# Involution filters: softmax over pixels by image pairs, read from PSUM, with turning and pooling by quarters of the batch

## The chip, the cores and the metric

The kernel runs on one core of one Trainium2 chip. The metric is device time in microseconds (us); the kernel before takes 2036.44 us, the median of three runs (2029.43 to 2036.8). TensorE, VectorE, ScalarE, GpSimd and SyncE each run their own instruction stream and meet at semaphores; in profile rows they are PE (PEld for its weight loads), DVE, ACT, POOL and SP.

## The reference

Four layers, each a token mixer and a mixture of experts with eight experts, over 16 images of 128 channels and 16x16 pixels, in 32-bit floats. The change lies in the first layer's mixer, an involution whose 7x7 filters are made from the image itself:

```python
query = x.reshape(b, c, hw)
key = jnp.einsum('bchw,oc->bohw', x, K_w) + K_b[None, :, None, None]
key = key.reshape(b, kk, hw).transpose(0, 2, 1)
key = jax.nn.softmax(key, axis=1)
filters = jnp.einsum('bcn,bnk->bck', query, key).reshape(b, c, k, k)
filters = jnp.einsum('bcij,oc->boij', filters, conv0_w) + conv0_b[None, :, None, None]
...
filters = jnp.einsum('bcij,oc->boij', filters, conv1_w) + conv1_b[None, :, None, None]
```

For each image and each of the 49 taps, a softmax runs over the 256 pixels, and its weights pool the 128 channels. Between the two channel mixes stand a norm over all channels and taps, a scale and shift, and a ReLU. The 49 taps per image and channel are then a depthwise convolution of that image.

## The kernel before, in words

`metaformer` calls one function per stage. Each stage opens a block in which every engine has its own program, and a barrier of all engines parts it from the next. The stage in question is `involution_filters`; ahead of it `layer_norm` leaves the normed activations twice in SBUF (`xn_cm`, channels on partitions, and `xn_tm`, pixels on partitions), and behind it `involution` uses the taps.

Sizes: `B` = 16 images, `HW` = 256 pixels, `T` = 4096 columns, `NB` = 8 chunks of `BANK` = 512 columns (two images each, one PSUM bank each), `J` = 32 tiles of 128 pixels, `KK` = 49 taps. `key` is a 49x4096 tile, taps on partitions. In the stage before the change, in the order of the work:

- SyncE loads five weight arrays, then issues 18 fills of the DRAM array `slots` and 4 of `results` (lines 295 to 308). The weights are waited for here; the fills are waited for by GpSimd in the first mixture of experts (line 1942).
- TensorE makes the logits, one matmul per chunk into bank c (line 314), in a loop of two turns by four.
- ScalarE copies each bank to `key` and adds the bias (line 349).
- VectorE waits for all eight copies, then takes the maximum per tap and image (line 378) and subtracts it (379); ScalarE takes the exponential of the whole tile in place (352); VectorE sums (381), inverts (382) and multiplies (383).
- TensorE turns `key` in 32 transposes into banks 0 to 3 (line 320); ScalarE copies each bank of 8 to `key_tm` (355); TensorE pools, two matmuls per image into banks 4 and 5 (327); ScalarE copies the result (359).
- Then the first channel mix (331, 363), the norm's sums through a matmul with ones (386 to 399), the second mix (341) and the taps with their bias (370).

The order is written out by hand. Engines wait on counting semaphores: `key` (logits made), `maxed`, `exped`, `soft` (product done), `turned`, `key_rows`, `pooled`. `chain` is a helper: it lets an engine wait for its own last instruction before the next one that reads its result. A table of functions is loaded into ScalarE ahead of an exponential or a square root when another one was in use (ACT_TABLE_LOAD rows).

## Time and profile before

| what | value |
|---|---|
| median of three runs | 2036.44 us (2029.43 to 2036.8) |
| the profiled execution | 2036.68 us |
| its span, first to last instruction | 2034.9 us |
| busy share of the span: PE, DVE, ACT, POOL | 68%, 62%, 38%, 47% |
| mean granted TensorE clock | 0.768 |
| stretch of this stage with the rest of it | 36 to 108 us |

The busy shares are means over stages with different limits, so the stretch of this stage is read by itself, from a timeline and from tables by stretch. A timeline row gives the start, the length, the engine, the line, the operation and, in brackets, how long the engine had been idle and whose instruction ended the wait. Some DVE and ACT rows have no shape; their shape then follows from the code.

### The profile page before, as it was taken

What the parts mean: (1) busy time and instruction counts of PE and PEld (TensorE: products, weight loads), DVE (VectorE), ACT (ScalarE), POOL (GpSimd) and SP (SyncE); (2) the same over time, 40 slices, a digit from 0 to 9 for tenths busy, and PEclk for the clock granted to TensorE, in tenths of its full rate; (3) what the DMA queues carried; (4) which work ended last, traced back from release to release, by engine and by line L of the source; (5) the groups of instructions that cost most, each with busy time, mean ns of one, the idle gap of its engine ahead of it and who ended that gap; (6) DMA issues with size and microseconds to landing.
All of it is one profiled execution on the core that took longest, in us unless ns stands there. A gap on an engine that the chain in (4) does not pass through costs nothing. (4 is left out here: it accounts for less than half of the span.)

```text
span 2034.9 us, 33983 instructions
## 1 busy us (share of the span) xinstructions
PE 1380.0 (68%) x8944; PEld 1006.0 (49%) x8945; DVE 1261.9 (62%) x2819; ACT 783.1 (38%) x1795; POOL 946.7 (47%) x797
## 2 busy tenths in 40 slices
PE   4479846995185566666665429835699456999993
PEld 2368735895132011111113318824699425898992
DVE  4479974233976999999996652358433485422334
ACT  2279722442155444444443313322233134544441
POOL 1010037753010699999993563507475301743551
PEclk7589956998585577766776659955799767899996
DMA  3700032224001334444443102151232303111224
GB/s 135 328 2 2 1 117 78 85 63 105 5 10 18 88 104 102 103 103 103 103 103 113 37 16 67 53 166 49 61 87 63 101 1 122 49 51 40 70 63 124
DMA packets 131467, 157.25 MB, mean 77 GB/s; under 512 B 19658, under 2 KB 96047, under 8 KB 130784
## 3 DMA queue, kind: packets, MB, share of 16 engines
q1 hardware_dynamic: 113968, 125.57, 22.3%
q0 software_dynamic: 17408, 30.60, 4.6%
q8 instruction: 40, 0.66, 0.1%
q14 instruction: 51, 0.42, 0.1%
HBM read 101.30 MB, written 59.64 MB: 79 GB/s over the span
## 5 line engine op out<-in xcount | busy, mean ns | idle before, releaser
L1954 POOL DMA_INDIRECT results<-ex_y,ex_x x288 | 290.4, 1008 | 277.1 <-DVE ex_y L1916 172.5
L1947 POOL DMA_INDIRECT slots<-ex_row,ex_idx x256 | 255.0, 996 | 235.8 <-DVE ex_idx L1693 133.4
L853 PE MATMUL ps<-xn_cm,ident 64*64 64x512 f32 x1024 | 211.9, 913 | 115.2 <-POOL xn_cm L976 114.9
L1464 PEld LDWEIGHTS ps<-ex_w_all,ex_hid 128*128 128x128 f32 x2304 | 278.5, 192 | 7.5 <-issue 1.0
L1464 PE MATMUL ps<-ex_w_all,ex_hid 128*128 x2304 | 280.7, 275 | 0.5 <-DVE ex_y L1916 0.4
L1453 PE MATMUL ps<-ex_xT,ex_w 128*128 128x256 f32 x1152 | 278.7, 386 | 0.7 <-DVE ex_xT L1902 0.7
L1607 ACT ACTIVATE ex_hid<-ps,ex_w_all 128x256 f32<-128x256 f32 x416 | 174.0, 470 | 253.4 <-PE ps L1453 252.4
L889 ACT ACTIVATE ps<-ss_dt_room,ss_a 128x510 f32 (+1 forms) x256 | 166.0, 680 | 236.0 <-DVE xn_cm L927 138.9
L1453 PEld LDWEIGHTS ps<-ex_xT,ex_w 128*128 128x128 f32 x1152 | 211.8, 194 | 24.7 <-DVE ex_xT L1902 1.0
L976 POOL TENSOR_TENSOR xn_cm<-xn_cm,xn_tm 128x1024 f32<-128x1024 f32 x64 | 150.5, 2352 | 130.0 <-DMA xn_tm<-bc 111.4
L1916 DVE TENSOR_TENSOR ex_y<-ps,ex_w_all 128x256 f32<-128x256 f32 x104 | 44.2, 425 | 193.7 <-PE ps L1464 193.7
L976 POOL TENSOR_TENSOR xn_cm<-scan_h,xn_tm 128x1024 f32<-128x1024 f32 x64 | 149.4, 2355 | 14.9 <-PE ps L853 14.8
L853 PEld LDWEIGHTS ps<-xn_cm,ident 64*64 64x64 f32 x1024 | 35.9, 177 | 217.3 <-POOL xn_cm L976 206.4
L1900 DVE COPY ex_w<-ex_w_all 128x512 f32 x152 | 67.1, 441 | 116.1 <-PE ps L1453 79.4
L473 ACT ACTIVATE inv_diag<-inv_ones_at,inv_tap 128x64 f32<-128x64 f32 x480 | 117.4, 337 | 13.7 <-PE ps L513 9.2
L513 PE MATMUL ps<-inv_pad,inv_diag 64*64 64x256 f32 x1920 | 113.6, 393 | 9.7 <-ACT inv_diag L473 7.1
L559 DVE SCALAR_TENSOR_TENSOR inv_acc<-inv_pad,inv_tap,inv_acc 128x256 f32<-128x256 f32 x288 | 115.0, 481 | 0.0
L927 DVE TENSOR_TENSOR_SCAN xn_cm<-ps,xn_tm 128x1024 f32<-128x1024 f32 x48 | 109.6, 2284 | 0.0
L513 PEld LDWEIGHTS ps<-inv_pad,inv_diag 64*64 64x64 f32 x1920 | 97.7, 136 | 23.8 <-issue 13.1
L243 PE MATMUL ps<-ident,xn_tm 128*128 128x128 f32 x96 | 25.8, 460 | 109.4 <-DVE xn_tm L227 109.4
L1273 PE MATMUL ps<-ident,ex_row 128*128 128x128 f32 x128 | 34.2, 432 | 92.8 <-DVE ex_row L1633 92.7
L1607 ACT ACTIVATE ex_hid<-ps 128x256 f32<-128x256 f32 x160 | 52.7, 381 | 102.4 <-PE ps L1453 102.4
(390 smaller groups left out, 2302.6 us busy)
## 6 DMA issues: line engine op xcount, KB each, us to landing
xn_tm<-bc SPq DMA_DIRECT2D x128, 256.0 KB, 3.5
ex_x<-slots SPq DMA_DIRECT2D x152, 129.0 KB, 2.2
slots<-fill SPq DMA_DIRECT2D x18, 924.5 KB, 14.3
ex_row<-results SPq DMA_DIRECT2D x32, 512.0 KB, 7.2
ex_w_all<-in_L_experts SPq DMA_DIRECT2D x24, 578.0 KB, 8.0
scan_b<-bc SPq DMA_DIRECT2D x32, 256.0 KB, 3.6
results<-ex_y,ex_x POOLq DMA_INDIRECT x288, 2.3
results<-fill SPq DMA_DIRECT2D x4, 1024.0 KB, 26.2
```

Source lines behind the costliest of these rows:

```text
L473: act.activation(diag[n % DIAGS][:, :], ones_at[:, :], ACT.Copy, scale=tap[u][:, k:k + 1])\
L513: last = pe.matmul(prod(u, way)[o:o + Q, :].rearrange(square, y=SIDE), d[r:r + Q, :], window(u, k)[r:r + Q], start=m == 0, stop=m == pairs ...
L559: dve.scalar_tensor_tensor(acc[u][:, :, :], window(u, k), tap[u][:, k:k + 1], acc[u][:, :, :], ALU.mult, ALU.add).then_inc(s["v_done"], 1)
L853: last = pe.matmul(y_ps[h][o:o + Q, :], core.ident[r:r + Q, r:r + Q], rows[r:r + Q, h, :], start=False, stop=stop)
L889: last = act.activation(decay[u][:, h, :, 1:HW], src[:, :, 1:HW], ACT.Exp, scale=m.a[:, h, n:n + 1])
L927: dve.tensor_tensor_scan(h_st[n % DEEP].rearrange("p h n -> p (h n)"), decay[n % 2].rearrange("p h b n -> p (h b n)"), inp[n % 3].rearrang ...
L976: pool.tensor_tensor(hc[n % 2], h_st[n % DEEP], over(c_row[n % DEEP], 1, HALVES), ALU.mult)\
L1453: last = pe.matmul(h_ps[u % 2][:, f, :], w1(w1buf[u % 2], f), xT[u % 2][:, :], start=True, stop=True)
L1464: last = pe.matmul(y_ps[u % 2][:, t, :], hid[u % 2][:, f, t * P:(t + 1) * P], of(e, at, at + C), start=f == 0, stop=f == FT - 1)
L1607: act.activation(hid[u % 2][:, f, :], h_ps[u % 2][:, f, :], act_fn, bias=of(e, B1 + f, B1 + f + 1) if bias else 0.0).then_inc(s["act"], 1)
L1947: pool.indirect_dma_start(core.slots, bass.IndirectOffsetOnAxis(ap=idx[:, k, g * GJ + j:g * GJ + j + 1], axis=0), row[k][:, g * GJ + j, :] ...
L1954: pool.indirect_dma_start(core.results, bass.IndirectOffsetOnAxis(ap=xbuf[v][:, t, C:C + 1].bitcast(I32), axis=0), ybuf[v][:, t, :], None, ...
```

## The change

The copies with bias (line 349) go. VectorE reads each bank of logits itself, as soon as its matmul is done, and takes the maximum of its two images; from that and the bias it makes `less`, the bias minus the maximum of the biased logits. ScalarE then takes the exponential straight from PSUM, one instruction per image, with `less` as the bias and with an accumulated output that gives the sum. VectorE multiplies by the inverted sums in quarters of four images. Turning is cut into quarters too, and the first quarter is pooled ahead of the last quarter's transposes. TensorE's loop over the logits is one turn of eight. The change's lines in the new file stand some 12 to 35 further down.

```diff
@@ -274,7 +274,7 @@
         c0_w, c1_w = buf("c0_w", [C, C]), buf("c1_w", [C, C])
         vecs = buf("vecs", [C, 2 + 2 * KK])
         key = buf("key", [KK, T])
-        kmax, ksum = buf("kmax", [KK, B]), buf("ksum", [KK, B])
+        kmax, ksum, less = buf("kmax", [KK, B]), buf("ksum", [KK, B]), buf("less", [KK, B])
         key_tm = buf("key_tm", [P, J, KK])
         f = buf("f", [C, B, KK])
         g = buf("g", [C, B, KK])
@@ -310,22 +310,34 @@
             @block.tensor
             def _(pe):
                 pe.wait_ge(s["w_in"], 80)
-                for c in turns(pe, NB, 4):
+                for c in turns(pe, NB, 8):
                     pe.matmul(core.ps[0:KK, bass.ds(c * BANK, BANK)], k_w[:, :], core.xn_cm[:, bass.ds(c * BANK, BANK)],
                               start=True, stop=True).then_inc(s["key"], 1)
 
-                pe.wait_ge(s["soft"], 1)
-                for j in range(J):
-                    at = (j // 8) * BANK + (j % 8) * KK
-                    pe.transpose(core.ps[:, at:at + KK], key[:, j * P:(j + 1) * P], core.ident[0:KK, 0:KK])\
-                        .then_inc(s["turned"], 1)
-
-                pe.wait_ge(s["key_rows"], 4)
-                for b in range(B):
-                    out = bank(4 + b // 8).rearrange("p (b k) -> p b k", k=KK)[:, b % 8, :]
-                    for h in range(2):
-                        pe.matmul(out, core.xn_tm[:, 2 * b + h, :], key_tm[:, 2 * b + h, :], start=h == 0, stop=h == 1)\
-                            .then_inc(s["pooled"], 1)
+                def turn(q):
+
+                    pe.wait_ge(s["soft"], q + 1)
+                    for j in range(8 * q, 8 * q + 8):
+                        at = q * BANK + (j % 8) * KK
+                        pe.transpose(core.ps[:, at:at + KK], key[:, j * P:(j + 1) * P], core.ident[0:KK, 0:KK])\
+                            .then_inc(s["turned"], 1)
+
+                def pool_images(q):
+
+                    pe.wait_ge(s["key_rows"], q + 1)
+                    for b in range(4 * q, 4 * q + 4):
+                        out = bank(4 + b // 8).rearrange("p (b k) -> p b k", k=KK)[:, b % 8, :]
+                        for h in range(2):
+                            pe.matmul(out, core.xn_tm[:, 2 * b + h, :], key_tm[:, 2 * b + h, :], start=h == 0, stop=h == 1)\
+                                .then_inc(s["pooled"], 1)
+
+                turn(0)
+                turn(1)
+                turn(2)
+                pool_images(0)
+                turn(3)
+                for q in range(1, 4):
+                    pool_images(q)
                 for h in range(2):
                     pe.wait_ge(s["conv0"], h + 1)
                     pe.matmul(bank(6 + h), c0_w[:, :], f[:, halves[h], :].rearrange("p b k -> p (b k)"),
@@ -344,16 +356,27 @@
             @block.scalar
             def _(act):
                 act.wait_ge(s["w_in"], 80)
-                for c in turns(act, NB, 4):
-                    wait_turn(act, s["key"], c + 1, core.passed)
-                    act.activation(key[:, bass.ds(c * BANK, BANK)], core.ps[0:KK, bass.ds(c * BANK, BANK)],
-                                   ACT.Identity, bias=k_b[:, :]).then_inc(s["key_out"], 1)
-                act.wait_ge(s["maxed"], 1)
-                act.activation(key[:, :], key[:, :], ACT.Exp).then_inc(s["exped"], 1)
-                for q in range(4):
+                def exponentials(c):
+
+                    act.wait_ge(s["maxed"], c + 1)
+                    for b in (2 * c, 2 * c + 1):
+                        at = slice(b * HW, (b + 1) * HW)
+                        last = act.activation(key[:, at], core.ps[0:KK, at], ACT.Exp, bias=less[:, b:b + 1],
+                                              accum_out=ksum[:, b:b + 1])
+                    last.then_inc(s["exped"], 1)
+
+                def key_rows(q):
+
                     act.wait_ge(s["turned"], 8 * q + 8)
                     act.activation(key_tm[:, 8 * q:8 * q + 8, :].rearrange("p j k -> p (j k)"),
                                    core.ps[:, q * BANK:q * BANK + 8 * KK], ACT.Copy).then_inc(s["key_rows"], 1)
+
+                for c in range(NB):
+                    exponentials(c)
+                    if c == NB - 1:
+                        key_rows(0)
+                for q in range(1, 4):
+                    key_rows(q)
                 for h in range(2):
                     act.wait_ge(s["pooled"], B * (h + 1))
                     act.activation(f[:, halves[h], :].rearrange("p b k -> p (b k)"), bank(4 + h), ACT.Copy)\
@@ -374,13 +397,25 @@
             def _(dve):
                 chain = Chain(dve, s["chain"])
 
-                dve.wait_ge(s["key_out"], NB)
-                chain(dve.tensor_reduce(kmax[:, :], key_b, AX.X, ALU.max))
-                dve.tensor_tensor(key_b, key_b, over(kmax[:, :], 2, HW), ALU.subtract).then_inc(s["maxed"], 1)
-                dve.wait_ge(s["exped"], 1)
-                chain(dve.tensor_reduce(ksum[:, :], key_b, AX.X, ALU.add))
-                chain(dve.reciprocal(ksum[:, :], ksum[:, :]))
-                dve.tensor_tensor(key_b, key_b, over(ksum[:, :], 2, HW), ALU.mult).then_inc(s["soft"], 1)
+                def soft(q):
+
+                    dve.wait_ge(s["exped"], 2 * q + 2)
+                    images = slice(4 * q, 4 * q + 4)
+                    chain(dve.reciprocal(ksum[:, images], ksum[:, images]))
+                    dve.tensor_tensor(key_b[:, images, :], key_b[:, images, :], over(ksum[:, images], 2, HW), ALU.mult)\
+                        .then_inc(s["soft"], 1)
+
+                dve.wait_ge(s["w_in"], 80)
+                for c in range(NB):
+                    dve.wait_ge(s["key"], c + 1)
+                    images = slice(2 * c, 2 * c + 2)
+                    chain(dve.tensor_reduce(kmax[:, images], core.ps[0:KK, c * BANK:(c + 1) * BANK]
+                                            .rearrange("k (b n) -> k b n", b=2), AX.X, ALU.max))
+                    chain(dve.tensor_scalar(kmax[:, images], kmax[:, images], k_b[:, :], None, ALU.add))
+                    dve.tensor_scalar(less[:, images], kmax[:, images], -1.0, k_b[:, :], ALU.mult, ALU.add).then_inc(s["maxed"], 1)
+                    if c >= 3 and c % 2:
+                        soft(c // 2 - 1)
+                soft(3)
 
                 dve.wait_ge(s["conv1_out"], 2)
                 dve.tensor_reduce(part[:, :], g[:, :, :], AX.X, ALU.add).then_inc(s["sums"], 1)
```

How the instructions stand on VectorE, from the stage's start to the first product (in the names, `filt_` is this stage, `ps` is PSUM; in brackets the semaphores waited for). Before:

```order
L378 TENSOR_REDUCE filt_kmax<-filt_key 49x16 [waits filt_key_out]
L379 TENSOR_TENSOR filt_key<-filt_key,filt_kmax 49x4096 [waits filt_chain]
L381 TENSOR_REDUCE filt_ksum<-filt_key 49x16 [waits filt_exped]
L382 RECIPROCAL filt_ksum<-filt_ksum 49x16 [waits filt_chain]
L383 TENSOR_TENSOR filt_key<-filt_key,filt_ksum 49x4096 [waits filt_chain]
L386 TENSOR_REDUCE filt_part<-filt_g 128x16 [waits filt_conv1_out]
```

With the change (the three rows of a pair come eight times, the two of a quarter after pairs 3, 5 and 7 and once more at the end):

```order
L412 TENSOR_REDUCE filt_kmax<-ps 49x2 [waits filt_key,filt_w_in]
L414 TENSOR_SCALAR filt_kmax<-filt_kmax,filt_k_b 49x2 [waits filt_chain]
L415 TENSOR_SCALAR filt_less<-filt_kmax,filt_k_b 49x2 [waits filt_chain]
...
L404 RECIPROCAL filt_ksum<-filt_ksum 49x4 [waits filt_exped]
L405 TENSOR_TENSOR filt_key<-filt_key,filt_ksum 49x1024 [waits filt_chain]
...
L421 TENSOR_REDUCE filt_part<-filt_g 128x16 [waits filt_conv1_out]
```

Five instructions became 32, all passes over 4096 columns are gone, and a wait for exponentials now stands between maxima.

How they stand on ScalarE, from the logits to the turned rows. Before:

```order
L349 ACTIVATE filt_key<-ps,filt_k_b 49x512
...
L352 ACT_TABLE_LOAD
L352 ACTIVATE filt_key<-filt_key 49x4096 [waits filt_maxed]
L355 ACTIVATE filt_key_tm<-ps 128x392 [waits filt_turned] x4
L359 ACTIVATE filt_f<-ps 128x392 [waits filt_pooled] x2
```

With the change (the pair of exponentials comes eight times):

```order
L364 ACT_TABLE_LOAD [waits filt_maxed]
L364 ACTIVATE filt_key,filt_ksum<-ps,filt_less 49x256 [waits filt_w_in]
L364 ACTIVATE filt_key,filt_ksum<-ps,filt_less 49x256
L364 ACTIVATE filt_key,filt_ksum<-ps,filt_less 49x256 [waits filt_maxed]
...
L371 ACTIVATE filt_key_tm<-ps 128x392 [waits filt_turned] x4
L382 ACTIVATE filt_f<-ps 128x392 [waits filt_pooled] x2
```

The table load now carries the wait for the first maximum, and the copies of turned rows stand behind all sixteen exponentials.

On TensorE, behind the logits, a piece of the difference (x32 is the number of such instructions in a row):

```order
-L320 MATMUL ps<-ident,filt_key 128x49 x32
-L327 MATMUL ps<-filt_key_tm,xn_tm 128x49 x32
...
+L322 MATMUL ps<-ident,filt_key 128x49 x24
+L331 MATMUL ps<-filt_key_tm,xn_tm 128x49 x8
+L322 MATMUL ps<-ident,filt_key 128x49 x8
+L331 MATMUL ps<-filt_key_tm,xn_tm 128x49 x24
```

The first eight pooling matmuls moved ahead of the last eight transposes; each lot of eight waits for its own quarter.

## Rows read from the trace of the kernel before

**Rows 1.** By stretch: length, busy us (instructions) of PE, PEld, DVE, ACT, POOL, clock, DMA, GB/s.

```profile
36.00:91.00 55.00, 27.07 (x113) 19.78 (x114) 17.90 (x5) 12.88 (x16) 0.00 (x0) 0.59 0.95 389
...
108.00:253.00 145.00, 130.74 (x2048) 114.25 (x2048) 130.40 (x336) 120.94 (x496) 13.27 (x44) 0.94 0.01 1
```

**Rows 2.** Timeline, from the logits to the last product.

```profile
40.68 9.50 PE L314 MATMUL ps<-xn_cm,filt_k_w 128*49 x16 [5.28 <-DMA filt_vecs<-in_L_vecs]
...
42.83 0.68 ACT L349 ACTIVATE filt_key<-ps,filt_k_b  x1 [6.79 <-PE ps L314]
...
46.10 0.68 ACT L349 ACTIVATE filt_key<-ps,filt_k_b  x1 [0.89 <-PE ps L314]
...
50.40 0.68 ACT L349 ACTIVATE filt_key<-ps,filt_k_b  x1 [0.18 <-PE ps L314]
...
51.11 4.41 DVE L378 TENSOR_REDUCE filt_kmax<-filt_key 49x16 f32<-49x4096 f32 x1 [16.24 <-ACT filt_key L349]
55.55 4.42 DVE L379 TENSOR_TENSOR filt_key<-filt_key,filt_kmax 49x4096 f32<-49x4096 f32 x1
60.01 3.62 ACT L352 ACTIVATE filt_key<-filt_key 49x4096 f32<-49x4096 f32 x1 [7.63 <-DVE filt_key L379]
...
63.65 4.41 DVE L381 TENSOR_REDUCE filt_ksum<-filt_key 49x16 f32<-49x4096 f32 x1 [3.68 <-ACT filt_key L352]
68.10 0.24 DVE L382 RECIPROCAL filt_ksum<-filt_ksum 49x16 f32<-49x16 f32 x1
68.38 4.42 DVE L383 TENSOR_TENSOR filt_key<-filt_key,filt_ksum 49x4096 f32<-49x4096 f32 x1
```

**Rows 3.** Timeline, transposes and pooling.

```profile
72.85 3.65 PE L320 MATMUL ps<-ident,filt_key 49*128 49x49 f32 x32 [22.66 <-DVE filt_key L383]
...
76.54 0.50 ACT L355 ACTIVATE filt_key_tm<-ps 128x392 f32<-128x392 f32 x1 [0.36 <-PE ps L320]
...
77.08 13.89 PE L327 MATMUL ps<-filt_key_tm,xn_tm 128*128 128x49 f32 x64 [0.59 <-ACT filt_key_tm L355]
...
91.01 0.50 ACT L359 ACTIVATE filt_f<-ps 128x392 f32<-128x392 f32 x1 [6.33 <-PE ps L327]
```

**Rows 4.** Timeline, the end of the stage and the next one's first instruction.

```profile
107.15 0.59 ACT L370 ACTIVATE taps<-ps,filt_vecs 128x392 f32<-128x392 f32 x1 [0.72 <-PE ps L341]
108.05 0.15 POOL L439 MEMSET inv_ones_at<- 128x64 f32 x1 [101.16 <-POOLq L291]
```

**Rows 5.** VectorE by line and shape, whole span; columns: count, busy us, mean ns, idle before.

```profile
L180 DVE COPY x_tm<-ps x8 | 5.4, 691 | 11.2 <-PE ps L173 11.2
...
L1741 DVE TENSOR_TENSOR x_tm<-x_tm,xn_tm 128x1024 f32<-128x1024 f32 x4 | 4.9, 1225 | 0.1
...
L1626 DVE TENSOR_SCALAR ex_mean<-ex_mean 128x8 f32<-128x8 f32 x16 | 2.8, 172 | 0.5
```

**Rows 6.** The same groups, ScalarE.

```profile
L1607 ACT ACTIVATE ex_hid<-ps,ex_w_all 128x256 f32<-128x256 f32 x416 | 174.0, 470 | 253.4 <-PE ps L1453 252.4
...
L1578 ACT ACTIVATE ex_warm<-eps 128x1 f32<-128x1 f32 x3 | 0.6, 197 | 0.0
```

**Rows 7.** Timeline, ScalarE in a later stage: a table load and its function.

```profile
271.45 1.28 ACT L1500 ACT_TABLE_LOAD   x1
272.74 0.26 ACT L1500 ACTIVATE ex_t<-ex_t 128x64 f32<-128x64 f32 x1
```

**Rows 8.** TensorE alone by stretch; columns: stretch, length, PE busy (instructions), clock, DMA.

```profile
50.20:50.70 0.50, 0.00 (x0) 1.00 1.13 473
...
52.20:52.70 0.50, 0.00 (x0) 0.75 1.13 459
...
77.00:84.00 7.00, 6.92 (x33) 0.50 1.00 412
```

**Rows 9.** Timeline, SyncE's issues of the fills.

```profile
38.99 21.26 SPq L302 DMA_DIRECT2D slots<-fill  x18
...
60.29 9.12 SPq L308 DMA_DIRECT2D results<-fill  x4
```

## The prediction

> **What bounds the kernel now.** I read the busy time by stretch first. The stage that makes the filters and the involution behind it differ at a glance: from 36 to 91 us TensorE, VectorE and ScalarE are busy 27.1, 17.9 and 12.9 of 55 us, while from 108 to 253 all three are busy over 80% [rows 1]. So the first stretch is a chain in which one engine works and the others wait, and what shortens the chain shortens the stage. Stages are parted by a barrier of all engines, so a stage that ends earlier starts the next one earlier.
>
> Next the timeline of that stretch, to see whose end starts whom. TensorE makes the logits from 40.68 in eight matmuls, and ScalarE copies each out with its bias, the first at 42.83, the last until 51.08. Only then does VectorE start: maximum, subtraction (4.4 us each), a wait for one exponential of 3.62 us, sum, reciprocal, product; it ends at 72.80 [rows 2]. Behind that stand 32 transposes (3.65 us), their copies by ScalarE up to 77.04, and the pooling matmuls from 77.08 to 90.97 [rows 3]. The rest of the stage (two channel mixes, the norm) ends with the taps at 107.74, and 0.3 us later the involution's first instruction runs [rows 4]. Two things thus take 50 us in a row: softmax until 72.80, transposes and pooling until 90.97.
>
> **The change, part by part.** *Maxima by pairs.* ScalarE's eight copies with bias go, and VectorE's 4096-wide maximum and subtraction go too. Each image pair now costs VectorE a maximum over 512 elements straight from PSUM and two operations on 2 columns. A 512-wide VectorE read of PSUM takes 0.69 us and a tiny one with a pointer scalar 0.17 [rows 5]; the chained waits cost 0.04 each (68.10 + 0.24 to 68.38 in [rows 2]). So 0.69 + 2 x 0.17 + 3 x 0.04 = 1.15 us a pair. The pair is ready when ScalarE could take it before: 42.83 for the first, 46.10 for the third, 0.86 apart from there to 50.40 [rows 2].
>
> *The exponential.* One of 4096 becomes 16 of 256, from PSUM, with a pointer bias and an accumulated sum. ScalarE from PSUM at 128x256 with a pointer bias takes 0.47 us [rows 6]. The accumulated output appears nowhere in the trace of before. Below, it is free: 0.47. Above, it is a second pass as long as the first: 0.94. I take 0.67, the 0.47 and the smallest ScalarE instruction, 0.20 [rows 6], as an extra read-out moves one column. VectorE's sum (4.41 us) goes for it.
>
> *The table load* stood between the last copy and the exponential, under VectorE's first maximum, and cost nothing. Now the load carries the wait for the first maximum, so it lies behind it: 42.83 + 1.15 = 43.98, and the first exponential follows 1.29 us later, at 45.27, as a load and the function behind it do elsewhere in this trace [rows 7]. At 1.34 us a pair, pairs 0 and 1 are done at 47.95.
>
> *The products by quarters.* 1024 elements from SBUF take 1.23 us [rows 5], the reciprocal 0.24 [rows 2], two waits 0.08: 1.55 a quarter, 6.2 in all against 4.7 before. That is the price of cutting.
>
> *VectorE's new chain.* From 46.10 on it finds the next pair ready always: six pairs and four quarters, 6 x 1.15 + 4 x 1.55 = 13.1 us, end at 59.20, if the exponentials keep up. They do: the first quarter starts at 48.40 (pairs 0 and 1 done at 47.95), the second at 52.25 (pair 3 done at 50.63), the third at 56.10 (pair 5 done at 53.78), the last at 57.65 (pair 7 done at 57.63). That last cover is just used up. If an exponential costs more than 0.67, VectorE waits there with nothing queued behind it; in the second quarter's wait the maxima of pairs 6 and 7 are queued, and ScalarE waits for those. Softmax gains 72.80 - 59.20 = 13.60.
>
> *Transposes and pooling.* TensorE no longer waits for the last product. Eight transposes cost 3.65/4 = 0.91 us and a quarter of the pooling 13.89/4 = 3.47 [rows 3]. The first two lots lie in TensorE's idle time. The third follows the third product (57.65) and ends at 58.61. ScalarE's first copy of turned rows stands behind all exponentials, 57.63 to 58.13, so the first pooling starts at 58.65; the last transposes stand behind it in the queue at 62.1, their product long done. In all 0.04 + 0.91 + 0.04 + 13.89 + 0.91: the pooling ends at about 73.4, not 90.97. From softmax's end that is 14.2 us instead of 18.2: 3.97 gained. The other three copies by ScalarE (0.50 each) end before the matmuls that read them.
>
> *Held at nothing:* SyncE's fills of the two DRAM arrays are issued until 69.41 [rows 9]; the stage's end moves to about 90.2, still 20 us behind, and no engine of this stage or the next reads them. The eight logits in one loop turn instead of two cost TensorE the same. Without that cover the barrier would wait for SyncE.
>
> **Sum.** 13.60 + 3.97 = 17.6 us. The profiled execution took 2036.68 us (span 2034.9), 0.24 above the median of the three runs, 2036.44. So 2036.68 - 17.6 = 2019.1, and **2019** against the median.
>
> A rule of the Trainium skill speaks against the cover of the first quarter. First the row: a table load of 1.28 us is followed by its function 0.01 us after its end [rows 7]. The page "ScalarE: Activation LUTs", section "What ACT_TABLE_LOAD costs", says that a switch costs a drain of about 1.38 us besides. By that the first quarter would start some 0.9 us later and, as an estimate from that page, the time would be 2020. The sum goes by the row.
>
> **The rivals.** (a) *The pooling runs at TensorE's higher clock.* The granted clock was 1.00 just after the logits, fell in 52.2 to 52.7, and was 0.50 (1.2 of 2.4 GHz) through the pooling, though TensorE was busy without a gap [rows 8]. With transposes right behind the logits and shorter idle times it could stay up. Then 13.89 halves: 6.9 less, 2012. For: the idle time ahead of the pooling falls from 22 us to a few. Against: 18 us of transposes and pooling in a row did not raise it. 7%. The Trainium skill's page "TensorE: Matmul & The Clock Gate", in "Why this matters for your kernels", advises keeping TensorE busy without gaps to have the higher clock; the trace of the pooling does not bear that out.
>
> (b) *The accumulated sum is dear, and ScalarE becomes the bound.* Beyond about 0.9 us an exponential, the chain is 45.27 + 16 exponentials + copy 0.50 + 0.04 + 13.89 + 0.91, that is 60.6 + 16e. At the bound of 0.94 the pooling ends at 75.6 (2021); it reaches the old 90.97 at e = 1.90, where nothing is gained; at e = 2.6 it ends at 102.2 and the time is 2048, slower. For: the output is in no row. Against: it would have to cost three to four times the whole pass. 1.26 to 1.9 (within 0.5%): 4%; above 2.5 (slower): 3%.
>
> (c) *The stage gains, and later stages give some of it back.* The runs of the same kernel spread from 2029.43 to 2036.8, so waits further on can move by 7 us with no change. If over 7 us go that way, 2027 to 2032. For: that spread. Against: behind this stage is a barrier and no transfer runs, so the next stage starts in the same state. 8%.
>
> (d) *The quarters do nothing,* because one product waits for another's exponentials and the pooling starts only after the last transposes: then only the 13.60 are left, 2023. Against: the order of instructions puts the first pooling ahead of the last transposes. 10%.
>
> **How the numbers follow.** The forecast (2016 to 2022 with its unknown prices: 0.47 to 0.94 an exponential, and a tenth on VectorE's 13.1 us) has 68%. About 0.5%, 10 us, is what a measurement of this kernel can tell from no change: 2026.3 is that bound. Faster by more: forecast, (a), (d) and a small part of (c), 0.86. Within: the middle of (b) and most of (c), 0.10. Slower: the end of (b), and a rest of (c), 0.04. For 8 times in 10 the range takes in (a) at 2012, with 1 us below it for the spread, and (d) with the beginning of (c) above: **2011 to 2026**.
>
> **What would show it.** Right: maxima of 49x2 at 0.65 to 0.75 us each; VectorE without idle time from 46 to 59; the last product's end at 58 to 60; the pooling's first matmul near 58.7, its end near 73.4 at a granted clock of 0.50; the taps at about 90; the involution as long as before. Wrong: ScalarE busy without gaps from 45 on with VectorE waiting for it (then (b)); pooling matmuls at half the time (a); a start of the experts less than 15 us earlier than before (c).

## The result, and the profile after

The changed kernel takes 2015.62 us, the median of four runs (2012.56 to 2018.47); four runs of the kernel before beside them have a median of 2035.97 (2029.43 to 2036.8). The ratio is 0.9907, with a 95% interval of 0.9893 to 0.9921. It is faster by more than a measurement can mistake, and inside the range of the prediction. The profiled execution took 2016.96 us with a span of 2015.2, at a mean granted clock of 0.764.

By stretch, with the columns of [rows 1], the stage and the two stretches behind it:

```profile
36.00:73.00 37.00, 27.93 (x114) 20.02 (x115) 13.73 (x32) 11.96 (x39) 0.00 (x0) 0.62 0.94 378
...
89.74:233.04 143.30, 129.89 (x2048) 113.96 (x2048) 130.47 (x336) 120.45 (x496) 12.87 (x43) 0.94 0.01 4
233.04:2015.20 1782.16, 1204.25 (x6708) 857.86 (x6708) 1082.25 (x2380) 638.00 (x1265) 927.87 (x734) 0.75 0.27 75
```

The last two of these in the kernel before:

```profile
108.05:252.74 144.69, 130.74 (x2048) 114.25 (x2048) 130.40 (x336) 120.94 (x496) 13.02 (x43) 0.94 0.01 1
252.74:2034.90 1782.16, 1200.52 (x6708) 857.00 (x6708) 1083.01 (x2380) 638.28 (x1265) 927.53 (x734) 0.76 0.28 75
```

What took 55 us until the pooling's end now takes 37. TensorE's busy time in it is the same (27.9 against 27.1), VectorE's is 4.2 us less, and most of the idle time between has gone. The involution behind it took 143.30 us against 144.69, and everything after it 1782.16 in both executions. So the profiled 19.7 us are 18.3 of this stage and 1.4 of an involution whose code did not change.

The timeline of the stage, where [rows 2 to 4] stood:

```profile
40.28 9.47 PE L314 MATMUL ps<-xn_cm,filt_k_w 128*49 128x512 f32 x16 [5.11 <-DMA filt_vecs<-in_L_vecs]
...
42.30 0.68 DVE L412 TENSOR_REDUCE filt_kmax<-ps 49x2 f32<-49x512 f32 x1 [7.57 <-PE ps L314]
...
43.58 1.28 ACT L364 ACT_TABLE_LOAD   x1 [7.78 <-DVE filt_less L415]
...
44.87 0.47 ACT L364 ACTIVATE filt_key<-ps,filt_less 49x256 f32<-49x256 f32 x1
...
45.24 0.19 ACT L364 ACTIVATION_READ_ACCUMULATOR filt_key<-ps,filt_less 49x1 f32 x1
...
45.34 0.46 ACT L364 ACTIVATE filt_key<-ps,filt_less 49x256 f32<-49x256 f32 x1
...
45.49 0.68 DVE L412 TENSOR_REDUCE filt_kmax<-ps 49x2 f32<-49x512 f32 x1 [0.37 <-PE ps L314]
...
47.71 0.16 DVE L404 RECIPROCAL filt_ksum<-filt_ksum 49x4 f32<-49x4 f32 x1
...
55.83 0.86 ACT L371 ACTIVATE filt_key_tm<-ps 128x392 f32<-128x392 f32 x2
...
56.13 0.16 DVE L404 RECIPROCAL filt_ksum<-filt_ksum 49x4 f32<-49x4 f32 x1
...
56.26 1.09 PE L322 MATMUL ps<-ident,filt_key 49*128 49x49 f32 x8 [2.46 <-DVE filt_key L405]
...
56.33 1.22 DVE L405 TENSOR_TENSOR filt_key<-filt_key,filt_ksum 49x1024 f32<-49x1024 f32 x1
...
57.28 3.65 PE L331 MATMUL ps<-filt_key_tm,xn_tm 128*128 128x49 f32 x16
...
60.86 1.09 PE L322 MATMUL ps<-ident,filt_key 49*128 49x49 f32 x8
...
61.88 10.48 PE L331 MATMUL ps<-filt_key_tm,xn_tm 128*128 128x49 f32 x48
...
89.74 0.15 POOL L474 MEMSET inv_ones_at<- 128x64 f32 x1 [82.85 <-POOLq L291]
```

Read it from the top. The exponentials (line 364) start 1.29 us after the start of the table load, with nothing between. The next image's starts 0.47 later, at 45.34, while the read-out of the first one's accumulator still runs (45.24 to 45.43). VectorE's last reciprocal (line 404) and product (405) carry no bracket: they waited for nothing. The last product ends at 56.33 + 1.22 = 57.55, and TensorE is then already pooling. The pooling ends at 61.88 + 10.48 = 72.36.

Step by step, in us, as differences of these rows and [rows 2 to 4]:

| stretch | before | after | gain | forecast |
|---|---|---|---|---|
| start to the first logit | 40.68 | 40.28 | 0.40 | 0 |
| first logit to the last product's end | 32.12 | 17.27 | 14.85 | 13.60 |
| last product's end to the pooling's end | 18.17 | 14.81 | 3.36 | 3.97 |
| pooling's end to the involution's first instruction | 17.08 | 17.38 | -0.30 | 0 |
| together | 108.05 | 89.74 | 18.31 | 17.6 |

The 0.40 in the first row is no gain of the change: the work ahead of the logits is the same. Nor is the -0.30 in the fourth a price of its instructions: the matmul of the norm's first sum took 0.61 us, at a granted clock of 0.50 (76.7 to 77.5), and 0.39 before, at 1.00 (95 to 96). The other 0.08 came with the first channel mix.

Prices of the single operations, by line and shape (count, busy us, mean ns of one, idle before):

```profile
L364 ACT ACTIVATE filt_key<-ps,filt_less 49x256 f32<-49x256 f32 x16 | 7.3, 462 | 3.1 <-DVE filt_less L415 2.9
L412 DVE TENSOR_REDUCE filt_kmax<-ps 49x2 f32<-49x512 f32 x8 | 5.4, 678 | 8.4 <-PE ps L314 8.4
L405 DVE TENSOR_TENSOR filt_key<-filt_key,filt_ksum 49x1024 f32<-49x1024 f32 x4 | 4.9, 1217 | 0.1
...
L364 ACT ACTIVATION_READ_ACCUMULATOR filt_key<-ps,filt_less 49x1 f32 x16 | 3.1, 192 | 0.0
L414 DVE TENSOR_SCALAR filt_kmax<-filt_kmax,filt_k_b 49x2 f32<-49x2 f32 x8 | 1.8, 220 | 0.3
```

TensorE alone by stretch (length, busy us, granted clock, DMA share, GB/s), where [rows 8] stood:

```profile
50.20:50.70 0.50, 0.18 (x3) 1.00 1.09 444
52.20:52.70 0.50, 0.00 (x0) 0.50 1.10 444
58.00:65.00 7.00, 7.00 (x37) 0.50 1.01 413
```

The clock fell while TensorE was idle, here between the first and the second lot of transposes (50.4 to 52.7), before the change right behind the logits, and stayed at 0.50 (1.2 GHz) through a pooling that was busy without a gap.

### The profile page after: what moved, and what is told of

Its sections match the earlier page's. It is cut to its first block and busy times, and to the rows that moved or that the text cites. A ratio compares the mean times of both kernels' runs of the same rounds, so it can differ in the third digit from the quotient of the medians.

```text
span 2015.2 us, 33996 instructions
## 1 busy us (share of the span) xinstructions
PE 1383.2 (69%) x8944; PEld 1006.5 (50%) x8945; DVE 1257.0 (62%) x2846; ACT 780.9 (39%) x1818; POOL 946.8 (47%) x797
## 5 line engine op out<-in xcount | busy, mean ns | idle before, releaser
L1642 ACT ACTIVATE ex_hid<-ps 128x256 f32<-128x256 f32 x160 | 52.7, 381 | 101.9 <-PE ps L1488 101.9
```

The source lines that it names most:

```text
L1642: act.activation(hid[u % 2][:, f, :], h_ps[u % 2][:, f, :], act_fn, bias=of(e, B1 + f, B1 + f + 1) if bias else 0.0).then_inc(s["act"], 1)
```

## The experiments

Edits are shown against the changed kernel. From one profiled execution to another the logits began between 39.5 and 40.7 us and took 8.5 to 9.7, though nothing ahead of them was changed. The kernels are therefore compared over the stretch from the end of the last logit to the involution's first instruction on GpSimd: 108.05 - 50.18 = 57.87 us before, 89.74 - 49.75 = 39.99 after. "Stretch" means this below, and a difference is against 39.99 unless the kernel before is named. The unchanged rest, from that instruction to the end of the span, took 1917.6 to 1926.9 us in the profiled executions, so single totals can differ by several us with no cause in the stage. The stretch has a smaller spread of its own: from the pooling's end to the involution it took 16.95 to 17.39 us (15.92 in the last kernel; the delayed one aside), and the third maximum began 4.0 to 4.3 us ahead of the last logit's end in the kernels with the same maxima. A few tenths of a us between two stretches therefore say nothing. Ratios are to the kernel before, run on the same chip.

**The new softmax without the quarters.** TensorE waits for all four products, makes all transposes, then pools, as before the change.

```diff
-                turn(0)
-                turn(1)
-                turn(2)
-                pool_images(0)
-                turn(3)
-                for q in range(1, 4):
+                pe.wait_ge(s["soft"], 4)
+                for q in range(4):
+                    turn(q)
+                pe.wait_ge(s["key_rows"], 4)
+                for q in range(4):
                     pool_images(q)
```

> The softmax by pairs and its quarter products as in the change, but TensorE turns and pools whole again: all 32 transposes wait for the last product, all pooling for the last copy. Theory A (my sum: the quarters gave about 4 us, the softmax the rest): the pooling ends at 75.8 instead of 72.4, the involution's first instruction is at 93.2 instead of 89.7, the total is about 2019. Theory B (the quarters of turning and pooling do nothing): 89.7, total as the changed kernel, 2015.6. Theory C (the quarters gave most): first instruction after 98, total above 2024.

2017.51 us (2016.73 to 2019.48), ratio 0.9922 [0.9909, 0.9935]. The stretch is 91.93 - 48.55 = 43.38, 3.39 longer. The absolute time of 93.2 was missed because the logits ended 1.2 us earlier here. The timeline:

```profile
56.66 3.65 PE L322 MATMUL ps<-ident,filt_key 49*128 49x49 f32 x32 [8.10 <-DVE filt_key L404]
...
60.89 13.89 PE L331 MATMUL ps<-filt_key_tm,xn_tm 128*128 128x49 f32 x64 [0.59 <-ACT filt_key_tm L370]
```

The wait of 8.10 us for the last product, the four lots of transposes in a row and the 0.59 for the copy are back. The quarters are worth 3.4 us on top of the new softmax, and the rest, 57.87 - 43.38 = 14.49, is the softmax's. Rival (d), quarters that do nothing, falls.

**The quarters without the new softmax.** Logits, copies with bias, maximum, subtraction, one exponential and sum are the old ones; product, transposes and pooling go by quarters. Only added lines are shown.

```diff
+                for c in turns(act, NB, 4):
+                    wait_turn(act, s["key"], c + 1, core.passed)
+                    act.activation(key[:, bass.ds(c * BANK, BANK)], core.ps[0:KK, bass.ds(c * BANK, BANK)],
+                                   ACT.Identity, bias=k_b[:, :]).then_inc(s["key_out"], 1)
+                act.wait_ge(s["maxed"], 1)
+                act.activation(key[:, :], key[:, :], ACT.Exp).then_inc(s["exped"], 1)
...
+                dve.wait_ge(s["key_out"], NB)
+                chain(dve.tensor_reduce(kmax[:, :], key_b, AX.X, ALU.max))
+                dve.tensor_tensor(key_b, key_b, over(kmax[:, :], 2, HW), ALU.subtract).then_inc(s["maxed"], 1)
+                dve.wait_ge(s["exped"], 1)
+                chain(dve.tensor_reduce(ksum[:, :], key_b, AX.X, ALU.add))
+                chain(dve.reciprocal(ksum[:, :], ksum[:, :]))
+                for q in range(4):
```

> The softmax of before (one pass each over 4096 columns), only its last product cut into quarters, and turning and pooling by quarters as in the change. Theory A: the third product ends near 72.1, so the pooling ends at 88.0 instead of 91.0, the involution's first instruction is at 105.0 instead of 108.05, the total is 2033. Theory B (quarters do nothing): 108.0, total 2036. Theory C (quarters gave most): before 98, total under 2026.

2028.98 us (2025.22 to 2032.67), ratio 0.9976 [0.9968, 0.9985]. The stretch is 105.39 - 50.19 = 55.20, 2.67 under the kernel before; 3.0 was expected.

```profile
68.38 4.62 DVE L397 TENSOR_TENSOR filt_key<-filt_key,filt_ksum 49x1024 f32<-49x1024 f32 x4
...
72.94 3.65 PE L331 MATMUL ps<-filt_key_tm,xn_tm 128*128 128x49 f32 x16
```

The products end at 73.00, 0.2 later than in one piece [rows 2], and the first pooling starts 0.06 ahead of that, where it was 4.28 behind [rows 3]. So the quarters need no new softmax. Both parts work, and add up: 15.2 or 14.5 for the softmax, 2.7 or 3.4 for the quarters, by the order in which they are taken.

**The sum back on VectorE.** No accumulated output; VectorE sums each quarter itself.

```diff
-                        last = act.activation(key[:, at], core.ps[0:KK, at], ACT.Exp, bias=less[:, b:b + 1],
-                                              accum_out=ksum[:, b:b + 1])
+                        last = act.activation(key[:, at], core.ps[0:KK, at], ACT.Exp, bias=less[:, b:b + 1])
...
+                    chain(dve.tensor_reduce(ksum[:, images], key_b[:, images, :], AX.X, ALU.add))
                     chain(dve.reciprocal(ksum[:, images], ksum[:, images]))
```

> The change without the accumulated output: VectorE sums each quarter itself, 1024 columns at about 1.22 us. Theory A (VectorE's chain sets the end, the accumulated output is cheap on ScalarE): three of the four sums lie ahead of the pooling, 3.8 us later; from the last logit to the involution's first instruction 43.8 us instead of 40.0. Theory B (the accumulated output costs ScalarE as much as it saves VectorE, rival b): the same 40.0 or less.

One run, 2013.85 us, a total that can't be set beside the 2015.62, as the unchanged rest took 1920.1 us here and 1925.5 in the changed kernel. The stretch is 91.97 - 48.44 = 43.53, 3.54 longer. Each sum is a row like this one in the timeline:

```profile
46.65 1.20 DVE L403 TENSOR_REDUCE filt_ksum<-filt_key 49x4 f32<-49x1024 f32 x1
```

Three of the four sums lie ahead of the third transposes, behind which the first pooling stands: 3 x 1.20 = 3.60. From the third maximum to the first pooling it took 59.96 - 44.44 = 15.52, and 57.28 - 45.49 = 11.79 in the changed kernel: 3.73 more, the three sums and some 0.04 for each wait. VectorE is the bound of this stretch, and what ScalarE's accumulator took off it counts in full.

**ScalarE's exponentials doubled.** Each is issued twice; what the first writes is not read.

```diff
+                        act.activation(twice[:, at], core.ps[0:KK, at], ACT.Exp, bias=less[:, b:b + 1], accum_out=unused[:, b:b + 1])
                         last = act.activation(key[:, at], core.ps[0:KK, at], ACT.Exp, bias=less[:, b:b + 1],
```

> The change with each exponential done twice, once into a tile that nobody reads, so that ScalarE needs 0.90 us an image instead of 0.45. Theory A (the cover is used up: ScalarE becomes the bound from the table load on, 16 x 0.90 from 44.9, then the first copy of turned rows): the pooling starts 2.6 later; from the last logit to the involution's first instruction 42.6 us instead of 40.0. Theory B (there is cover left, VectorE's 1.8 us a pair just takes them): 40.0 to 40.5. Theory C (each exponential's double shows in full): 47.

One run, 2010.77 us. The stretch is 91.38 - 48.13 = 43.25, 3.26 longer. From the first exponential to the first pooling it took 57.28 - 44.87 = 12.41 in the changed kernel and 59.28 - 44.23 = 15.05 here, 2.64 more, as expected; the rest of the 3.26 lies elsewhere in the stretch. The timeline:

```profile
48.00 0.17 DVE L406 RECIPROCAL filt_ksum<-filt_ksum 49x4 f32<-49x4 f32 x1 [1.58 <-ACT filt_key L366]
...
58.63 1.36 ACT L373 ACTIVATE filt_key_tm<-ps 128x392 f32<-128x392 f32 x3
58.88 0.17 DVE L406 RECIPROCAL filt_ksum<-filt_ksum 49x4 f32<-49x4 f32 x1 [2.21 <-ACT filt_key L366]
```

Now VectorE waits for ScalarE (1.58 and 2.21 us), as rival (b) has it, and ScalarE's first copy of turned rows starts where the chain of exponentials puts it: 44.23 + 16 x 0.90 = 58.63. From that copy's start to the first pooling it is 0.65 us, so the same sum in the changed kernel, (57.28 - 0.65 - 44.87) / 16, puts the point from which this copy decides at an estimated 0.74 us an image. The first quarter, which waits for four exponentials, would be held up a little earlier: its reciprocal ran at 47.71 in the changed kernel, and (47.71 - 44.87) / 4 = 0.71. 0.90 is past both, and the 0.44 to 0.47 that one costs is well short of them.

**The stage made as long as before.** Four products over `key`, which nothing reads any more, stand ahead of the norm's first sum.

```diff
+                for _ in range(4):
+                    chain(dve.tensor_tensor(key[:, :], key[:, :], key[:, :], ALU.mult))
                 dve.tensor_reduce(part[:, :], g[:, :, :], AX.X, ALU.add).then_inc(s["sums"], 1)
```

> The change with four products of 4096 columns on VectorE (in a tile that nobody reads any more) ahead of the norm's first sum: 17.8 us more on the stage's chain, what the change took off it. Theory A (stage time passes to the end one for one, and the 2 us beyond it in the changed kernel's total are the spread of the runs): the total equals that of before within 0.15%. Theory B (the change also speeds up later stages by 2 us): the total stays 0.1% or more under that of before, with the involution or the experts shorter than before.

2033.59 us (2030.02 to 2036.02), ratio 0.9999 [0.9990, 1.0008]. The added row of the timeline is 17.77 us:

```profile
76.18 17.77 DVE L422 TENSOR_TENSOR filt_key<-filt_key 49x4096 f32<-49x4096 f32 x4 [18.20 <-ACT filt_g L386]
```

The involution starts at 107.95, 0.10 from where it did before, and the total is back at the old one. The stage's time passes to the end one for one. Rival (c), a later stage that gives some of it back, falls. A gain of 2 us or more beyond the stage falls too. The interval is 1.8 us to either side, so this total alone does not decide on the involution's 1.4 us; its length in the other executions does. Here, and in the kernel with TensorE kept busy further down:

```profile
107.95:250.39 142.44, 129.70 (x2048) 113.28 (x2048) 130.36 (x336) 120.48 (x496) 13.02 (x42) 0.95 0.01 1
...
84.13:229.27 145.14, 130.08 (x2048) 115.16 (x2048) 130.45 (x336) 120.59 (x496) 12.88 (x42) 0.96 0.05 18
```

It is 1.4 us shorter behind a short stage, 2.3 behind one as long as before, and longer than before behind a still shorter one. Over the twelve profiled executions it took 141.5 to 145.1, so the 1.4 us are spread.

**Pooling in smaller lots, earlier.** The first two copies of turned rows go between the exponentials (ahead of pairs 4 and 6), the pooled sums into banks 0 and 1, and pooling by pairs between the transposes.

```diff
                 turn(0)
+                pool_pair(0)
                 turn(1)
+                pool_pair(1)
+                pool_pair(2)
                 turn(2)
-                pool_images(0)
+                pool_pair(3)
+                pool_pair(4)
                 turn(3)
...
                 for c in range(NB):
+                    if c in (4, 6):
+                        key_rows(c // 2 - 2)
                     exponentials(c)
```

> The change, with the copies of the first two lots of turned rows put between the exponentials, the pooled sums in the banks 0 and 1 that are free by then, and pooling put between the lots of transposes as soon as its rows are copied. Theory A (TensorE is the bound from the first copy at 51 on: 13.9 us of pooling and 2.8 of transposes in a row): the pooling ends at 67.7, the involution's first instruction is at 85.1, the total is 2011. Theory B (ScalarE's copies hold up the exponentials and VectorE behind them, and the transposes wait for the products): the first instruction is at 88 or later, total 2014 or more.

2011.42 us (2002.9 to 2012.19), ratio 0.9879 [0.9862, 0.9896]. The stretch is 83.82 - 48.73 = 35.09, 4.90 shorter. TensorE's idle time behind the logits had room for pooling that the change left behind the third product. The 85.1 of theory A, counted from the last logit, is a stretch of 35.35, so its size was right; but it had all pooling at the lower clock, and the first eight rows of pooling took 1.09 us here, at a clock of 1.00, against 3.65 for sixteen from 56.50 on.

**TensorE kept busy behind the logits.** Five logit matmuls (two rows each in the trace) are issued again between the transposes, into banks whose content is no longer needed; nothing reads them.

```diff
                 turn(0)
+                extra(1, 2)
                 turn(1)
+                extra(3, 3)
                 turn(2)
```

> The change, with five more logit matmuls, whose results nobody reads, in TensorE's idle times between the first three lots of transposes. Theory A (the granted clock is 1.00 as long as TensorE has matmuls, and the pooling keeps it): the pooling takes 7 us instead of 14, the involution's first instruction is at 82.5, the total is 2008.5. Theory B (the pooling itself lets the clock fall, whatever was ahead of it): granted clock 1.00 until the pooling starts, then 0.50 within some us; the first instruction at 86 to 89. Theory C (the matmuls are in the way of the transposes): 90 or later.

2006.34 us (2004.28 to 2007.32), ratio 0.9863 [0.9849, 0.9877]. The stretch is 84.13 - 48.01 = 36.12, 3.87 shorter, with more work in it. TensorE by stretch:

```profile
58.00:59.00 1.00, 1.00 (x11) 1.00 1.04 429
...
59.50:60.00 0.50, 0.50 (x5) 0.59 0.86 355
60.00:61.00 1.00, 1.00 (x6) 0.50 1.09 444
```

B is right in kind: the clock stays at 1.00 (2.4 GHz) into the pooling. TensorE runs 11 matmuls in the us from 58 and 6 in the us from 60. B's 86 to 89 was missed: with logits that end at 49.75 it would be 85.9. Theory A falls: TensorE had been busy without a gap since 54.78, from 55.41 on with pooling, when the clock fell.

**One operation a pair.** The maximum writes its negative straight into `less`; the two operations on 2 columns go. The bias then cancels out of the softmax, and the weights are the same.

```diff
-                    chain(dve.tensor_reduce(kmax[:, images], core.ps[0:KK, c * BANK:(c + 1) * BANK]
-                                            .rearrange("k (b n) -> k b n", b=2), AX.X, ALU.max))
-                    chain(dve.tensor_scalar(kmax[:, images], kmax[:, images], k_b[:, :], None, ALU.add))
-                    dve.tensor_scalar(less[:, images], kmax[:, images], -1.0, k_b[:, :], ALU.mult, ALU.add).then_inc(s["maxed"], 1)
+                    dve.tensor_reduce(less[:, images], core.ps[0:KK, c * BANK:(c + 1) * BANK]
+                                      .rearrange("k (b n) -> k b n", b=2), AX.X, ALU.max, negate=True).then_inc(s["maxed"], 1)
```

> The change with the negated maximum written by the reduction itself, so that the two operations on 2 columns go (the bias cancels: bias minus biased maximum is the negated maximum). Theory A (VectorE's chain sets the end from pair 2 to the third product): a pair costs 0.72 instead of 1.10 us, six pairs lie in the chain, the third product ends 2.1 earlier and so does the pooling; from the last logit to the involution's first instruction 37.9 us instead of 40.0. Theory B (ScalarE or the logits take over at once): under 1 us gained. Total 2013.5 or 2015.

2010.2 us (2008.52 to 2012.31), ratio 0.989 [0.9875, 0.9905]. The stretch is 85.08 - 49.27 = 35.81, 4.18 shorter, twice the 2.1 expected. The sign was right, the size was not. The first pooling starts 53.65 - 49.27 = 4.38 behind the last logit, 3.15 earlier than the 7.53 of the changed kernel, and the first lot then takes 2.63 us and not 3.65, since TensorE's clock was still up:

```profile
53.00:54.00 1.00, 0.98 (x11) 1.00 1.02 407
54.00:55.00 1.00, 1.00 (x10) 0.90 0.96 385
55.00:56.00 1.00, 1.00 (x6) 0.50 1.05 422
```

So 3.15 + 1.02 = 4.17 of the 4.18 are accounted for. The 3.15 have two parts: the third product ends 2.77 earlier (3.69 behind the last logit and not 6.46), and the eight transposes behind it take 0.63 us and not 1.02. The expectation thus left out the clock, 0.39 + 1.02 = 1.41, and had the maxima too dear: two in a row took 1.27 us, not twice the 0.72 that it reckoned with. That is the other 0.67 of the 2.77.

**Early pooling and one operation together,** with the copies one pair later than in the kernel of the early pooling.

```diff
-                    if c in (4, 6):
+                    if c in (5, 7):
                         key_rows(c // 2 - 2)
```

> The early pooling and the reduction that writes the negated maximum together. Theory A (each shortens a different part: the maxima the products, the early pooling the time after them; TensorE is the bound from the first copy on, at the higher clock at first): the pooling ends 14.5 after the last logit and the involution's first instruction comes 31.9 after it (40.0 in the changed kernel), the total is about 2006. Theory B (once TensorE is the bound, shorter maxima give nothing more than e3): 35, total as e3's 2011.

2006.12 us (2003.87 to 2007.5), ratio 0.9872 [0.9848, 0.9895]. The stretch is 81.89 - 49.12 = 32.77, 7.22 shorter, nearer to the 31.9 of theory A than to the 35 of theory B. Of the two gains, 4.90 + 4.18 = 9.08, most is there. TensorE by stretch, busy without a gap and with a clock that falls in the second row:

```profile
52.00:54.00 2.00, 2.00 (x18) 1.00 1.01 404
54.00:56.00 2.00, 2.00 (x15) 0.61 1.01 407
56.00:58.00 2.00, 2.00 (x11) 0.50 1.02 418
```

**The same with four logit matmuls between the pooling lots,** again unread:

```diff
                 turn(0)
+                extra(1)
+                pool_pair(0)
                 turn(1)
+                pool_pair(1)
+                extra(3)
+                pool_pair(2)
                 turn(2)
-                pool_images(0)
+                pool_pair(3)
+                extra(5)
+                pool_pair(4)
                 turn(3)
-                for q in range(1, 4):
-                    pool_images(q)
+                pool_pair(5)
+                extra(5)
+                pool_pair(6)
+                pool_pair(7)
```

> As the run before it, with four unread logit matmuls of 0.86 us between the lots of pooling. Theory A (they hold the granted clock at 1.00 through the pooling): all pooling at half the time, its end 12.5 after the last logit, the involution's first instruction 30 after it, total about 2004. Theory B (they are too few, the clock falls as before, and they are in the way): 32 to 35.

2004.57 us (2003.7 to 2006.55), ratio 0.9866 [0.9844, 0.9889]. The stretch is 79.00 - 48.56 = 30.44, 9.55 shorter. TensorE by stretch:

```profile
54.00:56.00 2.00, 2.00 (x21) 1.00 1.00 407
...
60.00:62.00 2.00, 2.00 (x12) 1.00 1.01 414
62.00:64.00 2.00, 2.00 (x13) 1.00 1.02 418
```

The clock is 1.00 until the pooling's end at 63.08, and the stretch is 2.33 us shorter than without the added matmuls. Less than half of that is the pooling's: it ends 63.08 - 48.56 = 14.52 behind the last logit, where 12.5 was expected, and 15.39 without the added matmuls. The rest lies in the stage's end, where the clock is still up. The first channel mix in this kernel, and then in the one without:

```profile
62.91 1.68 PE L357 MATMUL ps<-filt_f,filt_c_w 128*128 128x392 f32 x4
...
64.31 2.95 PE L347 MATMUL ps<-filt_f,filt_c_w 128*128 128x392 f32 x4
```

So theory A had the clock right, and that its 30 came true owes something to luck: the pooling ended 2.0 us later than it said, and a term it did not have gave most of that back. The ratio's interval lies wholly below that of the changed kernel (0.9893 to 0.9921), as does that of the kernel with five unread matmuls. The total can't be told from the one before it or from the one with five unread matmuls, as their intervals overlap.

## Why the prediction was right, and where its terms were off

The mechanism held: a stage that was a chain of one engine after another became one in which VectorE is the bound and the others work beside it. 18.31 us of stage stand against 17.6, or 17.91 without the 0.40 ahead of the first logit. The end came out nearer than the terms, because two errors have opposite signs.

*The exponential was mis-sized.* 0.67 us an image was taken, between 0.47 and 0.94. It measured 0.44 to 0.47 from one image to the next, the lower bound: the read-out of 0.19 that was added is there, as a row of its own, but it overlaps with the end of its function and the start of the next. The term lay off the path, so the sum did not suffer. The cover called "just used up" was 0.2 us wide at its place: the last read-out is over at 55.92, the last reciprocal starts at 56.13. And the point from which ScalarE decides is some 0.7 (0.71 by the first quarter, 0.74 by the first copy), not the "about 0.9" of rival (b): that rival's own sum, 60.6 + 16e, meets the forecast's 73.4 at e = 0.80 already, and VectorE's chain is shorter than was thought.

*The quarter was priced too high:* 1.55 taken, 1.34 measured from one to the next. A reciprocal of 4 columns took 0.16, not the 0.24 of 16 columns, and the waits overlap with the rows. Four times 0.21 is 0.84. *The pair* came out at 1.10 against 1.15 by two errors: the maximum was as forecast (0.68 against 0.69), each operation on 2 columns took 0.22 against 0.17, which was read from rows of 8 columns [rows 5], and the waits cost nothing beside the rows. From pair 2's maximum on, VectorE took 57.55 - 45.49 = 12.06 us, not 13.1, and pair 2 came 0.2 earlier after the first logit than forecast. These 1.25 us are what softmax gained beyond the 13.60.

*The quarters gave 3.36, not 3.97.* With the shorter quarter, third and last product ended 1.34 apart, so the first pooling could start only 0.27 ahead of the last product's end instead of 0.55: 0.28, of which 0.21 is the quarter and 0.07 the third transposes. The last transposes took 61.88 - 60.86 = 1.02 and not 0.91, and the pooling cut in two 3.58 + 10.48 = 14.06 and not 13.89: another 0.28. The rest is rounding.

*The table load* behaved as the row had it: the exponential starts 0.01 after the load's end, 44.87. The drain of about 1.38 us besides, which the Trainium skill's page "ScalarE: Activation LUTs" states in "What ACT_TABLE_LOAD costs", does not show at this load. ScalarE had been idle for 7.78 us ahead of it, but the load of [rows 7] began 0.02 us after the instruction before it had ended, and no drain shows there either.

*The rivals.* (a) did not come in the changed kernel: the pooling ran at 0.50. But there is something to be had: of two kernels with more work for TensorE, one had the higher clock for part of the pooling and one for all of it. The Trainium skill's advice in "TensorE: Matmul & The Clock Gate", "Why this matters for your kernels", to keep TensorE busy without gaps, agrees with the traces up to the start of the pooling and not within it: with the pooling busy without a gap, the clock fell past 59.5 in one kernel and between 53.5 and 55 in three others. In two of these three TensorE had stood idle until 51.94 and 53.02, so there the idle time can be behind the fall as well. (b) came only with every exponential doubled, and then as a longer wait, not as a loss against before. (c) and (d) were tried and fell.

*The total* is 20.35 lower by the medians and 19 by the ratio (0.0093 x 2036). The delayed kernel, whose interval is some 2 us to either side, shows no gain beyond the stage's 18.3, and the involution's 1.4 us lie inside its spread of 141.5 to 145.1; what makes its length vary was not settled. The kernel with the old softmax has 4.9 us by its ratio for 2.67 in the stretch; the difference is of the size by which the unchanged rest varies, and was not pursued.

## What to carry to other kernels

A softmax over whole tiles, in which copy, maximum, subtraction, exponential and sum follow one another, can go straight from PSUM in pieces as the matmuls deliver them; its price was here that of the busiest engine, and each small operation on that engine counted in full. Read what the other engine has to spare before giving it a sum: here 0.46 us an image where some 0.7 would decide. When an idle time on TensorE goes, look at the granted clock of what follows, since an earlier start can be worth more than its own length.

## What the runs showed of the hardware that was not expected

The accumulated output of ScalarE is a separate row of 0.19 us, yet images of 256 columns from PSUM follow each other at 0.44 to 0.47 us with it, no more than the function's own 0.46.

Uninterrupted pooling did not hold TensorE's granted clock. During matmuls of 128 rows, 128x128 weights and 49 columns it fell from 1.00 to 0.50 in four kernels, between 53 and 60 us. In two of them TensorE had begun again at 51.94 and 53.02 after an idle time; in the other two it had been busy since 50.34 and 54.78 when the clock fell, at about 54.5 and 59.6. With single 512-column matmuls between lots of eight to sixteen of them, and transposes, the clock was 1.00 from 50 to 64 us. What of this mix decides was not tried.

A maximum that writes its negative took 0.68 us, as the plain one did, so the two operations behind it could go at no cost.
